# Folding x2 on GpSimd before two 128-column Hadamard products, with the head's loads, zeros and decay reordered

## What was changed

GpSimd adds and subtracts the two 128-column halves of x2 (`fold`), the sum and the difference are transposed, and each is multiplied by a 128-column Hadamard table into its own half of the bank. The table in memory shrinks by 128 KB. The q/k weights are loaded in two halves, one by SyncE and one by ScalarE, as the second load of each. The zeros of `v_aug` are written by GpSimd, first in its order. On VectorE `set_decay` stands behind `norm1.0` and `norm1.1`. One warming matmul is left out, and all orders are new; of these only the beginnings and the parts around the fold are shown.

```diff
-WARM = 9, 4
+WARM = 9, 3
...
     "SP": """
-        load_x.0 load_x.2 load_x.3 load_wlin.0 load_tables.0 load_cross.0 load_ffn.0 load_gates.0 load_slots.0
-        rows1.0 rows3.0 rows2.0 rows2.1 rows1.1 rows3.1 rows1.2 rows2.2 rows3.2 rows_m.0 rows1.3 rows3.3 rows2.3
+        load_x.0 load_lin_qk.0 load_x.2 load_x.3 load_tables.0 load_ffn.0 load_wlin.0 load_cross.0 load_gates.0
+        load_slots.0 rows1.0 rows2.0 rows3.0 rows1.1 rows2.1 rows3.1 rows3.2 rows2.2 rows_m.0 rows1.2 rows2.3
+        rows1.3 rows3.3 rows_m.1 rows_m.2 rows_m.3 store_y.0 store_y.1 store_y.2 store_y.3""",
...
     "PE": """
-        warm.0@0 warm.1@1 xn1_t.0@0 xn1_t.1@1 lin_qk.0@2 lin_v.0@3 lin_qk.1@1 lin_v.1@0 xn1_t.2@3 den.0@2
-        lin_qk.2@4 den.1@5 den_t.0@2 xn1_t.3@3 lin_v.2@5 den_t.1@3 lin_out.0@2 lin_qk.3@4 lin_v.3@5 qk.0@0
+        warm.0@0 warm.1@1 xn1_t.0@0 xn1_t.1@1 lin_qk.0@0 lin_v.0@1 lin_qk.1@2 xn1_t.2@3 lin_v.1@1 lin_qk.2@0
+        den.0@1 den.1@2 lin_v.2@1 den_t.0@2 xn1_t.3@3 den_t.1@4 lin_out.0@5 lin_qk.3@4 lin_v.3@5 qk.0@0 less1.0
...
     "ACT": """
-        load_x.1 load_lin_qk.0 load_lin.0 zero_v.0 zero_v.1 zero_v.2 zero_v.3 exp_decay.0 copy_xn1_t.0
+        load_x.1 load_lin_qk.1 load_lin.0 exp_decay.0 copy_xn1_t.0 copy_xn1_t.1 exp_lin.0 exp_lin.1 copy_xn1_t.2
...
     "DVE": """
-        zero_warm.0 set_consts.0 stats1.0 stats1.1 set_decay.0 norm1.0 norm1.1 stats1.2 stats1.3 set_ident_b.0
+        zero_warm.0 set_consts.0 stats1.0 stats1.1 norm1.0 norm1.1 set_decay.0 stats1.2 stats1.3 phi.0
...
     "POOL": """
-        root1.0 root1.1 root1.2 root1.3 spread_decay.0 times_q_ks.0 times_q_kv.0 times_q_ks.1 times_q_kv.1
+        zero_v.0 zero_v.1 zero_v.2 zero_v.3 root1.0 root1.1 spread_decay.0 root1.2 root1.3 times_q_kv.0
...
+        k_rows2.3 apply_gate.0 apply_gate.1 fold.0 fold.1 root3.0 root3.1 apply_gate.2 apply_gate.3 fold.2
+        fold.3 root3.2 root3.3 sums1.0 sums1.1 sums2.0 sums2.1 sums1.2 sums2.2 sums1.3 sums2.3""",
...
+            def load_lin_qk(c):
+
+                sp.dma_start(wqkv[:, c, 0:2 * D], A["w_qkv"][c * P:(c + 1) * P, 0:2 * D]).then_inc(w_lin_qk_in[c], 16)
...
             def step_x2_t(p):
                 out = free_bank("x2_t", p)
-                pe.wait_ge(x2_done, done(p))
+                pe.wait_ge(folded_done, done(p))
                 for c in range(CH):
-                    last = turn(out[:, c * P:(c + 1) * P], x2[:, p, c * P:(c + 1) * P], ident)
+                    last = turn(out[:, c * P:(c + 1) * P], folded[:, p % RING, c], ident)
                 last.then_inc(x2_t_ps, 1)
...
                 for i in range(CH):
-                    last = mm(out[:, 0:D], x2_t[:, p % RING, i, :], had256[:, i, :], start=(i == 0), stop=(i == CH - 1))
+                    last = mm(out[:, i * P:(i + 1) * P], x2_t[:, p % RING, i, :], had_fold[:, i, :])
                 last.then_inc(had1_ps, 1)
...
-            def zero_v(p):
-
-                act.wait_ge(warm_zeroed, 1)
-                apply(v_aug[:, p].rearrange("p b r h c -> p (b r h c)"),
-                      q1_t[:, 0, 0, 0:1].broadcast_to([P, NB * NHP * VW]), ACT.Copy).then_inc(v_aug_zeroed, 1)
...
+            def zero_v(p):
+
+                g.memset(v_aug[:, p].rearrange("p b r h c -> p (b r h c)"), 0.0).then_inc(v_aug_zeroed, 1)
...
+            def fold(p):
+                u = p % RING
+                pool.wait_ge(x2_done, done(p))
+                if p >= RING:
+                    pool.wait_ge(x2_t_ps, done(p - RING))
+                low, high = x2[:, p, 0:P], x2[:, p, P:D]
+                g.tensor_tensor(folded[:, u, 0], low, high, ALU.add)
+                g.tensor_tensor(folded[:, u, 1], low, high, ALU.subtract).then_inc(folded_done, 1)
...
-    had256 = hadamard(D) * np.float32(D ** -0.5) * (np.arange(D) > 0)
+    had_fold = hadamard(P) * np.float32(D ** -0.5)
```

More of the change, by code:

```diff
@@ L58 @@
     "SP": """
-        load_x.0 load_x.2 load_x.3 load_wlin.0 load_tables.0 load_cross.0 load_ffn.0 load_gates.0 load_slots.0
-        rows1.0 rows3.0 rows2.0 rows2.1 rows1.1 rows3.1 rows1.2 rows2.2 rows3.2 rows_m.0 rows1.3 rows3.3 rows2.3
-        rows_m.1 rows_m.2 rows_m.3 store_y.0 store_y.1 store_y.2 store_y.3""",
+        load_x.0 load_lin_qk.0 load_x.2 load_x.3 load_tables.0 load_ffn.0 load_wlin.0 load_cross.0 load_gates.0
+        load_slots.0 rows1.0 rows2.0 rows3.0 rows1.1 rows2.1 rows3.1 rows3.2 rows2.2 rows_m.0 rows1.2 rows2.3
@@ L62 @@
+        rows1.3 rows3.3 rows_m.1 rows_m.2 rows_m.3 store_y.0 store_y.1 store_y.2 store_y.3""",
     "PE": """
-        warm.0@0 warm.1@1 xn1_t.0@0 xn1_t.1@1 lin_qk.0@2 lin_v.0@3 lin_qk.1@1 lin_v.1@0 xn1_t.2@3 den.0@2
-        lin_qk.2@4 den.1@5 den_t.0@2 xn1_t.3@3 lin_v.2@5 den_t.1@3 lin_out.0@2 lin_qk.3@4 lin_v.3@5 qk.0@0
-        den.2@3 less1.0 lin_out.1@5 den.3@4 den_t.2@3 less2.0 v.0@2 den_t.3@4 lin_out.2@3 lin_out.3@2 qk.1@4
-        v.1@3 w_mean.0@2 less1.1 max.0.0@0 max.0.1@6 less2.1 qk.2@2 max.0.2@0 qk.3@4 max.0.3@6 less1.2 max.0.4@0
@@ L67 @@
[L67 to L76, removed]
@@ L77 @@
-        q2_t.3@2 down.2@7 down.3@2""",
-    "ACT": """
-        load_x.1 load_lin_qk.0 load_lin.0 zero_v.0 zero_v.1 zero_v.2 zero_v.3 exp_decay.0 copy_xn1_t.0
[L80 to L89, removed]
@@ L90 @@
-    "DVE": """
-        zero_warm.0 set_consts.0 stats1.0 stats1.1 set_decay.0 norm1.0 norm1.1 stats1.2 stats1.3 set_ident_b.0
[L92 to L102, removed]
@@ L103 @@
-    "POOL": """
-        root1.0 root1.1 root1.2 root1.3 spread_decay.0 times_q_ks.0 times_q_kv.0 times_q_ks.1 times_q_kv.1
[L105 to L108, removed]
+        warm.0@0 warm.1@1 xn1_t.0@0 xn1_t.1@1 lin_qk.0@0 lin_v.0@1 lin_qk.1@2 xn1_t.2@3 lin_v.1@1 lin_qk.2@0
@@ new lines @@
+        den.0@1 den.1@2 lin_v.2@1 den_t.0@2 xn1_t.3@3 den_t.1@4 lin_out.0@5 lin_qk.3@4 lin_v.3@5 qk.0@0 less1.0
+        den.2@5 lin_out.1@4 den.3@5 w_mean.0@3 less2.0 den_t.2@2 den_t.3@5 lin_out.2@2 lin_out.3@5 v.0@3 qk.1@0
+        max.0.0@4 max.0.1@6 qk.2@2 less1.1 max.0.2@4 less1.2 max.0.3@6 less2.1 max.0.4@4 less2.2 v.1@0
+        mix_bias.0@1 v.2@2 v.3@1 qk.3@4 m_t.0@0 max.1.0@2 max.1.1@6 max.1.2@0 less1.3 max.1.3@2 less2.3
+        prob.0.0@6 prob.0.1@4 max.1.4@0 prob.0.2@6 max.2.0@2 max.2.1@4 prob.0.3@0 prob.0.4@6 pv.0.0@2 pv.0.1@2
@@ new lines @@
+        m_t.1@3 pv.0.2@2 max.2.2@0 max.2.3@4 pv.0.3@2 pv.0.4@2 max.2.4@0 prob.1.0@6 max.3.0@2 prob.1.1@4
+        prob.1.2@0 prob.1.3@6 max.3.1@2 max.3.2@4 pv.1.0@0 m_t.2@1 pv.1.1@0 pv.1.2@0 max.3.3@2 prob.1.4@4
+        max.3.4@6 att2.0@1 prob.2.0@2 prob.2.1@4 pv.1.3@0 pv.1.4@0 pv.2.0@2 m_t.3@3 prob.2.2@6 prob.2.3@4
+        prob.2.4@0 att2.1@3 pv.2.1@2 pv.2.2@2 prob.3.0@4 prob.3.1@6 prob.3.2@0 pv.2.3@2 pv.2.4@2 att2_t.0@3
+        att2_t.1@4 up_w.0@5 mix.0@3 mix.1@4 att2.2@2 pv.3.0@3 pv.3.1@3 prob.3.3@0 prob.3.4@6 ct.0@2 ct.1@4
@@ new lines @@
+        pv.3.2@3 pv.3.3@3 pv.3.4@3 x2_t.0@4 x2_t.1@2 att2_t.2@6 att2.3@3 had1.0@4 had1.1@2 att2_t.3@3 mix.2@6
+        mix.3@3 q1_t.0@4 ct.2@3 q1_t.1@2 ct.3@6 up.0@7 x2_t.2@6 up.1@2 x2_t.3@3 had1.2@6 had1.3@7 q1_t.2@6
+        q1_t.3@7 up.2@6 up.3@7 had2.0@6 had2.1@3 down_w.0@7 q2_t.0@6 had2.2@2 q2_t.1@3 had2.3@6 q2_t.2@2
+        down.0@3 down.1@7 q2_t.3@6 down.2@2 down.3@6""",
+    "ACT": """
+        load_x.1 load_lin_qk.1 load_lin.0 exp_decay.0 copy_xn1_t.0 copy_xn1_t.1 exp_lin.0 exp_lin.1 copy_xn1_t.2
+        exp_lin.2 copy_xn1_t.3 sum_weights.0 exp_lin.3 part1.0 part2.0 sum_weights.1 part3.0 raise_weights.0
+        part1.1 spread_v.0 part1.2 part2.1 part2.2 part3.1 part3.2 round_weights.0 spread_v.1 spread_v.2
+        spread_v.3 keep_m.0 part1.3 part2.3 part3.3 exp.0.0 exp.0.1 exp.0.2 raise_weights.1 exp.0.3 keep_m.1
+        exp.0.4 copy_att2.0 exp.1.0 exp.1.1 exp.1.2 keep_m.2 exp.1.3 exp.1.4 exp.2.0 exp.2.1 copy_att2.1
+        keep_m.3 exp.2.2 exp.2.3 exp.2.4 exp.3.0 exp.3.1 copy_att2_t.0 copy_att2_t.1 copy_att2.2 relu_mix.0
+        relu_mix.1 exp.3.2 exp.3.3 exp.3.4 round_weights.1 copy_att2.3 copy_x2_t.0 copy_att2_t.2 copy_x2_t.1
+        keep_up.0 copy_att2_t.3 relu_mix.2 round1.0 relu_mix.3 round1.1 lower_q1.0 lower_q1.1 relu_up.0
+        copy_x2_t.2 relu_up.1 copy_x2_t.3 square.0 square.1 round1.2 round1.3 lower_q1.2 lower_q1.3 relu_up.2
+        square.2 relu_up.3 square.3 round2.0 round2.1 lower_q2.0 keep_down.0 round2.2 lower_q2.1 round2.3
+        lower_q2.2 lower_q2.3""",
@@ new lines @@
+    "DVE": """
+        zero_warm.0 set_consts.0 stats1.0 stats1.1 norm1.0 norm1.1 set_decay.0 stats1.2 stats1.3 phi.0
+        set_v_ones.0 times_v.0 norm1.2 norm1.3 scan.0 phi.1 times_v.1 scan.1 invert.0 invert.1 divide.0
+        set_ident_b.0 divide.1 phi.2 residual1.0 stats2.0 times_v.2 scan.2 norm2.0 phi.3 times_v.3 scan.3
+        invert.2 residual1.1 invert.3 divide.2 stats2.1 divide.3 set_band.0 scale_weights.0 norm2.1 residual1.2
+        residual1.3 stats2.2 stats2.3 norm2.2 max.0.0 max.0.1 max.0.2 max.0.3 max.0.4 norm2.3 set_mix_bias.0
```

(43 more changed lines are left out.)

## The program it belongs to

```python
x = x + linear_attention(layernorm(x))   # q, k, v = x @ w_qkv; q, k -> elu + 1
                                         # causal scans s_t = decay * s_{t-1} + (k*v | k), 16 heads
                                         # q * scan_kv / max(sum(q * scan_k), 1e-6) @ w_out
x = x + cross(layernorm(x), ctx)         # 8 heads over the channels (256 rows of 64), band |i-j| <= 64,
                                         # softmax, w_out, relu(o) * ctx, w_ct
x = x + ffn(layernorm(x))

def hbitlinear(x, w):                    # used twice: 256 -> 512, square(relu), 512 -> 256
    xh = fwht(x)                         # Walsh-Hadamard over the channels, / sqrt(n)
    xq = act_quant(xh, 8)                # scale by the row's largest |value|, round
    return xq @ weight_quant(w).T        # weights rounded to -1, 0, 1
```

## The kernel as it stood

| what | before |
|---|---|
| measured time, median of 3 | 111.6 us (111.44 to 111.87) |
| profiled execution: its own time / span of its slowest core | 111.63 us / 109.8 us |
| spans of the 8 cores | 108.0 to 109.8 us |
| busy share PE, DVE, ACT, POOL | 85%, 70%, 63%, 26% |
| TensorE busy and granted clock, 0 to 8.2 us | 5.24 us, 1.00 |
| the same, 8.2 to 13.8 us | 5.44 us, 0.70 |
| the same, 50 to 78 us | 26.16 us, 1.00 |
| the same, 78 to 90 us | 11.80 us, 1.00 |
| the same, 90 to 98 us | 6.39 us, 0.79 |
| the same, 98 to 109.8 us | 6.98 us, 1.00 |
| q/k weights (512 KB, one DMA issued by ScalarE at 1.18 us) | 6.8 us to landing |

### Its profile

The page is one execution under the profiler, slowest core; times in us unless marked ns, Lnnn a source line. Parts: engine busy times, 40 slices in busy tenths (PEclk is TensorE's granted clock), DMA queues, the critical chain, the costliest instruction groups (busy, mean ns, idle before and its releaser), DMA issues.

```text
span 109.8 us, 3741 instructions; the slowest of 8 cores (108.0 to 109.8 us)
## 1 busy us (share of the span) xinstructions
PE 92.9 (85%) x1516; PEld 70.5 (64%) x1517; DVE 77.0 (70%) x228; ACT 69.7 (63%) x112; POOL 28.8 (26%) x50
## 2 busy tenths in 40 slices
PE   5939998998699796876999789899999994996790
PEld 2307998996476454764767667587788692885650
DVE  2528289689988999999799793031069978857951
ACT  2972221307752794688538989897936987838770
POOL 0215105416421817250000000000043535673000
PEclk9996699999999999999999999999999999769999
DMA  2999999730224276463000000000000000000023
GB/s 59 254 248 332 245 227 204 158 75 0 72 79 134 67 204 184 130 201 103 9 9 6 15 0 6 15 0 6 6 0 3 0 0 0 3 0 0 6 91 100
DMA packets 7208, 8.92 MB, mean 81 GB/s; under 512 B 952, under 2 KB 5912, under 8 KB 7128
## 3 DMA queue, kind: packets, MB, share of 16 engines
q1 hardware_dynamic: 6120, 6.99, 24.6%
q10 hardware_dynamic: 688, 0.92, 3.1%
q0 software_dynamic: 384, 0.79, 2.5%
HBM read 4.92 MB, written 0.52 MB: 50 GB/s over the span
## 4 chain that ended last, share of the span: by engine, by line
PE 46%; DVE 15%; issue 12%; ACT 10%; SPq 6%; DMA 3%; POOL 3%; ACTq 1%; POOLq 0%; DVEq 0%
PE banks L516 40%; PE banks L520 7%; SPq L480 4%; ACT v_aug L848 4%; DMA qk_mov<-qk_parts 3%; SPq L475 2%; ACT probs L848 2%; DVE top L1313 2%; DVE blk_max L1210 2%; ACT q_h L848 2%; POOL q_ks L1373 1%; POOL q_kv L1380 1%; DVE x L1258 1%; ACT L848 1%; DVE sums L1164 1%
## 5 line engine op out<-in xcount | busy, mean ns | idle before, releaser
L1210 DVE TENSOR_REDUCE blk_max<-banks 128x16 f32<-128x1024 f32 x20 | 23.1, 1215 | 1.2 <-PE banks L516 1.2
L848 ACT ACTIVATE probs<-banks 128x1024 f32<-128x1024 f32 x20 | 19.7, 1021 | 5.5 <-PE banks L516 5.2
L516 PE MATMUL banks<-qk_mov 64*64 64x192 bf16 (+1 forms) x512 | 16.0, 234 | 3.7 <-issue 1.3
L516 PEld LDWEIGHTS banks<-qk_mov 64*64 64x64 bf16 x512 | 10.0, 106 | 7.2 <-DVE blk_max L1210 2.7
L516 PE MATMUL banks<-xn_t,wqkv 128*128 128x128 f32 x96 | 13.3, 300 | 0.1
L516 PE MATMUL banks<-probs,v_aug 128*32 128x128 f32 (+1 forms) x256 | 12.8, 305 | 0.6 <-ACT probs L848 0.3
L516 PEld LDWEIGHTS banks<-xn_t,wqkv 128*128 128x128 f32 x96 | 12.9, 214 | 0.5 <-issue 0.4
L516 PE MATMUL banks<-band,ident_b 64*64 64x192 bf16 (+2 forms) x288 | 12.7, 234 | 0.0
L848 ACT ACTIVATE qk_parts<-banks,first 128x512 bf16<-128x512 f32 x12 | 7.9, 682 | 5.6 <-PE banks L516 5.6
L1407 POOL TENSOR_TENSOR gated<-mixed,gate 128x256 f32<-128x256 f32 x4 | 2.9, 724 | 32.2 <-ACT mixed L848 32.2
L516 PEld LDWEIGHTS banks<-probs,v_aug 128*32 128x32 f32 x256 | 8.1, 109 | 4.0 <-issue 1.3
(11 more groups left out here) (134 smaller groups left out, 184.1 us busy)
## 6 DMA issues: line engine op xcount, KB each, us to landing
qk_mov<-qk_parts SPq DMA_DIRECT2D x20, 64.0 KB, 2.4
qk_mov<-in_slots SPq DMA_DIRECT2D x2, 512.0 KB, 15.9
qk_mov<-qk_parts SPq DMA_DIRECT2D x8, 128.0 KB, 2.5
qk_mov<-qk_parts POOLq DMA_DIRECT2D x12, 64.0 KB, 2.4
wqkv<-in_w_qkv ACTq DMA_DIRECT2D x1, 512.0 KB, 6.8
w_raw<-in_w_up SPq DMA_DIRECT2D x1, 512.0 KB, 10.4
w_raw<-in_w_down SPq DMA_DIRECT2D x1, 512.0 KB, 15.0
gate<-in_ctx SPq DMA_DIRECT2D x1, 512.0 KB, 16.5
```

The source lines that it names most:

```text
L516: return nc.tensor.matmul(out, lhsT=lhsT, rhs=rhs, start=start, stop=stop, skip_group_check=not check)
L848: return nc.scalar.activation(out, in_, func, **kw)
L1210: v.tensor_reduce(out, pair_of("max", p, j)[:].rearrange("p r (w t) -> p r w t", t=BLK), AX.X, ALU.max).then_inc(unit_max_done, 1)
```

## Forecast, written ahead of the run

The prediction took the first pair's chain to be bound by program order, with ScalarE's zeros ahead of it, and TensorE to be near full from 50 to 90. Sum: 111.6 - 2.8 - 0.2 = 108.6 us, range 106.7 to 110.8.

## On the chip

Slower: a run takes 3.0% more time than it did.

| | before | after |
|---|---|---|
| measured time, median of 4 | 111.56 us (111.44 to 111.87) | 115.03 us (114.58 to 116.79) |
| ratio | | 1.0305, 95% interval 1.023 to 1.038 |
| profiled execution: its time / span of its slowest core | 111.63 / 109.8 us | 115.43 / 113.7 us |
| busy share PE, DVE, ACT, POOL (slowest core) | 85%, 70%, 63%, 26% | 88%, 69%, 59%, 31% |

The account below looks back on a forecast made before the run.

Parts of the forecast that it names:

- Zeros on GpSimd in 4 to 5 us, x normalised near 5.8, products near 7: Head: with ScalarE freed of zeros and weights split, the first q/k product starts near 7 instead of 9.31, 2.3 us earlier.
- 3.3 us earlier behind the first products: Head: 2.3 us from the earlier first q/k product plus another 1 us if TensorE's clock stays up.
- 2.8 of 3.3 us reach the end: Head to end: 2.8 us of the lead survives as TensorE is nearly full from 50 to 90; row moves and loads lose some.
- The clock stays up, and that saves 1 us: First q/k products: TensorE no longer falls idle, saving 1 us of the 1.66 us between slow and later 24 matmuls.
- The fold takes 0.9 us more between the residual and its transposes and is paid for by shorter products, 0.2 us gain in all: Tail: GpSimd passes add about 0.9 us per pair, Hadamard products shed up to half of 4.0 us; net gain 0.2 us.
- The way to the other side: GpSimd's zeros hold the root: Slower case: zeros hold the root past 7.8, no head gain, fold latency 0.9 us twice, 113.0 us; slower given 0.06.

## Afterwards

### Why the prediction was wrong

The forecast was 108.6 us; the kernel took 115.03 us against 111.56 us. The main cause is the new orders, which the prediction gave no term: alone, without fold or new head, they cost the whole loss. They cost it partly by waits of TensorE and partly by TensorE's granted clock, which falls to 0.50 behind such waits on most cores. A second cause lies on top: the new head lets cores fall to 0.81, and those are the slowest ones in the changed kernel.

- **The new orders leave TensorE waiting in the head, and the clock falls to 0.50 on most cores.** With the new orders alone the kernel took 115.13 us against 111.38 us (ratio 1.031, 1.023 to 1.039). A core that kept its clock had a span of 108.1 us; one whose clock dropped near 30 us had 113.7 us. On all eight cores TensorE waited 1.24 or 1.25 us for the second pair's q times the scanned k (0.15 us on a core of the kernel before) and 0.87 us for the first bf16 part (0.33 us before). Six of eight cores then read 0.50 at some time between 20 and 37 us; in the kernel before none did from 16 to 40 us. Two cores with the same waits did not drop. One of these still took 110.8 us, about 2 us more than cores of the kernel before with the same mean clock, so a part of the loss is the waits themselves.
- **The new head runs into the 0.81 clock.** With the new head alone, 5 of 6 executions had cores at 0.81, and the median was 116.06 us against 111.97 us. With 3 warming matmuls instead of 12 in the same kernel, none of 5 had such a core, and it took 111.28 us against 111.38 us, but on another chip. On the chip of the new head alone, the full change with 3 warming matmuls had such cores in none of 5 executions, the full change with the old head in none of 4, and the kernel before in 1 of 7. The full change with all its warming had them in 4 of 4, in an earlier series. On one chip, then, the 0.81 clock came with the new head and its full warming and hardly without them; that the warming alone decides is likely, but no two kernels that differ in it alone ran side by side.

Removing one cause does not help much. With the old head put back and fold and new orders kept, the kernel took 115.54 us against 111.97 us. With few warming matmuls in the full change, and no core at 0.81, it took 114.27 us against 111.97 us: about two thirds of the loss stay without the 0.81 clock. With the new head, the old orders and all the warming it took 116.06 us. Only with both causes gone, and the fold too, was the time that of before (111.28 us against 111.38 us). In the changed kernel as measured, the slowest core was one at 0.81 (113.7 us, against 108.2 to 109.5 us for the four that never stayed at it).

Point by point:

- *Zeros on GpSimd in 4 to 5 us, x normalised near 5.8, products near 7.* Right in kind, nearly in size: 3.62 us for the zeros, 5.98, and 7.84, when the weights had come.
- *3.3 us earlier behind the first products.* On the slowest core that was read, it came true: the first exponential started 3.05 us earlier (9.97 against 13.02). On cores that had kept the full clock before, it started at 11.43 or 11.44, so the gain there was 1.5 us.
- *2.8 of 3.3 us reach the end.* This step failed. On cores that kept the full clock about 1.1 us reached the end (106.1 against 107.2 us with the new head alone). The lead is lost before the scan: VectorE waited 1.31 and 1.00 us for x of pairs 2 and 3, whose loads now stand behind the q/k weights, and the first denominator product, behind the scan, started at 14.66, 14.86 and 15.62 us on three such cores against 15.59 before: at most 0.9 us of the lead were left. And the time is that of the slowest of eight cores, whose mean clock was below 0.99 in every execution on record. The head was read from the slowest core, whose clock was 0.70 there on average.
- *The clock stays up, and that saves 1 us.* It did stay up in the head, to about 12 us on all eight cores: 24 products took 2.92 us instead of 4.50. The 1 us was there only for the five of eight cores that had stood at 0.70 to 0.72 in that stretch. That several cores might then fall to 0.81 was no rival of the prediction.
- *The fold takes 0.9 us more between the residual and its transposes and is paid for by shorter products, 0.2 us gain in all.* The latency was sized rightly: 0.64 us became 1.57 us. The balance was wrong: the fold alone took 113.15 us against 111.38 us (ratio 1.014, 1.008 to 1.020). The products saved 1.7 us of TensorE's time, but TensorE waited 2.1 us for the fold, and from the residual to the end of the first two pairs' Hadamard products it was 4.76 us instead of 4.04.
- *The new orders.* They were given no term at all, without a reason, and this step failed most: they cost 3.75 us alone.
- *The way to the other side: GpSimd's zeros hold the root.* They did not; the root started at 5.39. The time lay beyond even this scenario's 113.0 us, by another cause. The scenario's own terms, 111.6 and twice 0.9, add up to 113.4.

What stays open: why the 0.81 clock takes one pair of cores and not another, whether it needs the loads beside the matmuls, and how far it depends on the chip. With the feed-forward weights, gates and slot fills held back behind the first scan, one of four executions had such cores, against four of four. That is a hint and not a proof. Which of the moved steps is needed for the drops to 0.50 was not tried one by one; that the waits cause them is read from where they stand, and does not explain the two cores that had the waits and no drop. How the loss of the new orders divides between waits and clock is likewise only read from the cores of one execution.

The Trainium skill's page "TensorE: Matmul & The Clock Gate", section "Seeing it yourself", says that the limit at 13/16 depends on current and so on data. No run here varied the data.

### What to carry to other kernels

A change that lets all cores work densely at once can lose on the chip what it wins in each core: look at the granted clock of every core, not at the slowest core's timeline alone, and count the cores below full clock over several executions. A gain read on the slowest core may be one that the other cores never had to give. When reordering steps of TensorE, keep an independent step between two that wait for other engines: here waits of 1.24 and 0.87 us, in place of 0.15 and 0.33, stood ahead of stretches at half clock on six cores of eight. Four of these dropped behind the first wait, two behind the second, and two cores with both waits did not drop. Follow a lead to the next step that needs several inputs; moving one load forward moves another back. When work goes to an idle engine, what it adds between producer and consumer counts before what it saves elsewhere.

### What the runs showed that was not expected

- The 0.81 clock comes in pairs of cores (0 and 1, 2 and 3, 4 and 5, 6 and 7), one to three pairs at a time. In two of the four executions of the changed kernel the pairs made up one whole die, in the other two neither die fell as a whole.
- Nine matmuls of zeros fewer before 6 us went with its absence: 9 of 10 executions with 12 warming matmuls and the new head had such cores, none of 10 with 3. With 12 and the late loads it was 1 of 4, and in the kernel before, with 13, 1 of 14. The executions come from different chips.
- Half of the core executions with the old head and the new body, fold and orders (16 of 32), had a mean clock of 0.939 to 0.955, none of the 56 of the kernel before beside them. With the orders alone it was 8 of 32, and the largest single wait read there was 1.25 us.
- The granted clock read 1.00 from the start of the span even where products ran a third slower than the next of their kind (3.84 against 2.84 us for 24), after 3 warming matmuls and a pause.
- GpSimd took 3.62 us for four clears of 1,024 columns, where ScalarE took 3.89 us, and 0.46 us for a sum of 128 columns against 0.72 us for 256: halving the columns does not halve the time.
